# A Perceiver block on one core: another order of the first attention's tiles, the second attention's scores in one run of four row groups, and fewer filler matmuls

## The chip, the cores and the metric

The kernel runs on one NeuronCore of a Trainium2 chip. The metric is the device time of one execution in microseconds (us). The profiled execution comes with a trace, which has the engines TensorE (PE, and PEld for its weight loads), VectorE (DVE), ScalarE (ACT), GpSimd (POOL) and SyncE (SP, which issues DMAs).

## The reference

The input is x (256 tokens of 256 features) and a context of 4096 rows of 256. Three residual steps follow each other, everything in float32:

```python
def ln(x): return (x - mean(x)) / sqrt(var(x) + 1e-5)

q = ln(x)                                    # 1: attention over the context, one head
x = x + softmax(q @ ctx.T) @ ctx             #    256 x 4096 scores, not scaled

q, k, v = split(ln(x) @ w_attn.T, 3)         # 2: causal attention, 16 heads of 16, ALiBi
att = softmax(q_h @ k_h.T / 4 + slope_h * (j - i) if j <= i else -inf)
x = x + concat(att @ v_h) @ w_proj.T

s = (ln(x) @ Wg.T).T                         # 3: eight experts, each takes its 32 best tokens
top, idx = top_k(s, 32); w = softmax(top)
h = silu(xg @ W1.T) * (xg @ W3.T)            #    xg = ln(x)[idx], 512 hidden
x = x + scatter_add(idx, (h @ W2.T) * w)
```

## The kernel before, in words

Each engine runs a list of instructions written out by hand; semaphores tie the lists together, so an instruction that waits holds back all that stands behind it on its engine. The 256 tokens are two blocks of 128 (block 0 and block 1), one token per partition.

**First attention.** The context comes in eight chunks of 512 rows, once as keys (`ctx_t`) and once as values (`ctx_v`). Each chunk is split into a high and a low part: ACT rounds (`split_k` L704, `split_v` L708), POOL subtracts (L401, L406; keys of chunks 0 and 1 on DVE). A score tile is one chunk by one block, six matmuls of 512 columns (L906 to L917); the last two need the low part of the keys. The list `TILES` (L36) sets the order of the 16 tiles: chunks 0 to 5 alternate between the blocks, then chunks 6 and 7 of block 0, then 6 and 7 of block 1. DVE copies each tile out and takes its maximum (`keep_scores`, L492); after block 0's last tile it makes the shift of the softmax (`shift_of`, L498 and L499), ACT takes the exponentials (L738), PE transposes them (`transpose_of`, L944), ACT and DVE split them again (L745, L504), and PE multiplies with the values (`values_of`, L956 to L960). `transpose_of(0)` stands on PE ahead of the last score tile. The values of block 0, then of block 1, follow without a break.

**Second attention.** Block 0 has four units of four heads, block 1 eight units of two heads (256 keys). For each unit DVE adds the bias and takes the row minimum (`bias_unit`, L552), ACT takes exponentials with their sum (`exp_heads`, L796), PE transposes (`transpose_unit`, L1029), DVE or ACT copies the transposed unit out of PSUM (L563; L809 for units 1, 3, 5 and 7 of block 1, `ACT_COPIES`), and PE multiplies with v for each group of four heads (`values_group`, L1048). The sums are inverted and spread on DVE (`spread_sums`, L568 and L569), transposed on PE (`sums_T`, L1056), copied (`take_sums`, L574) and multiplied in (`normalize_y`, L579). `project` (L1061) and `add_projected` (L584) make the new x. For block 1 the projections of q and k come in two halves of eight heads (`project_queries_and_keys_1`, L989 and L995). A head's scores contract over 32 rows only, so up to four row groups of the PE array can work beside each other. The first eight heads of block 1 are one run of eight matmuls over four row groups (L1015); they fill the PSUM banks 4 to 7. The second eight heads write the same banks, so each may only start once DVE has read the first: `more_scores(0)` does row groups 0 and 1 after bias 1, `more_scores(2)` row groups 2 and 3 after bias 3.

**Experts.** `norm_of_projected` gives mean and variance of each block, POOL the power -1/2 (L396) and then the normalised rows (L429). PE transposes x itself (L890), multiplies with the centred gate weights (`router_logits`, L1166; the centring on PE is L1138 and on DVE L644), DVE scales by the standard deviation (`scale_logits`, L594), PE transposes the logits (L1172), and DVE takes eight maxima in each of four rounds (L665, L667). PE runs matmuls of the identity on itself that nobody reads (`keep_warm`, L886): eight ahead of the transposes of block 1 and four in each round. Gather, up, down and scatter are matmuls (L1208 to L1250); the result leaves in two DMAs, one for each half of the columns (L362).

## Time and profile before

| what | value |
|---|---|
| time, median of 3 runs | 122.11 us |
| lowest and highest of them | 121.95 and 123.99 us |
| the profiled execution's own time | 121.29 us |
| its span in the trace | 119.3 us |
| around the span | 1.99 us |

All times of rows below count from the start of the span. In a timeline row the first number is the start in us, the second the duration; what stands in brackets is how long the engine had been idle just before, and who ended it.

### The profile page before, as it was taken

How to read it: one execution, taken by the hardware profiler on the slowest of the kernel's cores; microseconds unless marked ns; L12 is line 12 of the kernel's file. 1: busy time of each engine (PE TensorE's matmuls, PEld its weight loads, DVE VectorE, ACT ScalarE, POOL GpSimd, SP SyncE). 2: the span in 40 equal slices, each digit the busy share in tenths (PEclk: the TensorE clock that was granted, in tenths of full speed). 3: DMA queues.
4: the chain of work that ended last, by engine and by line, in shares of the span. 5: the costliest groups of instructions: out<-in, count | busy, mean ns of one | idle time of the engine just before them, and what ended most of it. 6: DMA issues, size and time to landing. Idle time of an engine off the chain costs nothing.

```text
span 119.3 us, 2387 instructions
## 1 busy us (share of the span) xinstructions
PE 107.4 (90%) x903; PEld 86.4 (72%) x903; DVE 61.4 (51%) x207; ACT 66.5 (56%) x148; POOL 44.7 (37%) x51
## 2 busy tenths in 40 slices
PE   4999959997999999999999789889979797999980
PEld 4877738885899999999999566568549596334760
DVE  0778424556552435821488756994944484022131
ACT  4364799872888898534299612978830423811200
POOL 7156299999999990100000120000142703000000
PEclk9999999999999999999999999999999999999999
DMA  2999999991099840000000589898900000000003
GB/s 89 297 371 420 415 411 411 408 401 33 5 352 486 384 192 0 0 3 0 5 0 0 176 352 522 352 516 363 516 30 0 0 0 0 5 0 0 5 0 88
DMA packets 4010, 22.69 MB, mean 190 GB/s; under 512 B 544, under 2 KB 1056, under 8 KB 3616
## 3 DMA queue, kind: packets, MB, share of 16 engines
q1 hardware_dynamic: 4000, 22.55, 47.5%
q8 instruction: 7, 0.11, 0.4%
q14 instruction: 3, 0.02, 0.1%
HBM read 22.29 MB, written 0.26 MB: 189 GB/s over the span
## 4 chain that ended last, share of the span: by engine, by line
PE 67%; DVE 9%; DMA 7%; ACT 5%; issue 3%; POOL 2%; SPq 2%; DVEq 0%; ACTq 0%
DMA v_raw<-ctx_v 7%; PE bank L956 7%; PE bank L960 6%; PE bank L958 6%; PE bank L944 6%; PE bank L1226 6%; PE bank L886 4%; PE bank L917 4%; PE bank L1241 3%; PE bank L1015 3%; PE bank L1029 2%; POOL k_lo L401 2%; PE bank L1250 2%; PE bank L1061 2%; DVE biased L552 2%
## 5 line engine op out<-in xcount | busy, mean ns | idle before, releaser
L396 POOL TENSOR_TENSOR rstd<-vareps,power 128x1 f32<-128x1 f32 x6 | 4.2, 707 | 45.2 <-DVE vareps L456 45.2
L956 PE MATMUL bank<-v_hi,p_hi 128*128 128x258 f32 x64 | 19.5, 304 | 0.0
L504 DVE TENSOR_TENSOR p_lo<-bank,p_hi 128x512 fp32r<-128x512 f32 x16 | 11.1, 691 | 14.6 <-ACT p_hi L745 14.4
L960 PE MATMUL bank<-v_hi,p_lo 128*128 128x258 f32 x64 | 18.1, 283 | 0.0
L958 PE MATMUL bank<-v_lo,p_hi 128*128 128x256 f32 x64 | 18.0, 281 | 0.0
L406 POOL TENSOR_TENSOR v_lo<-v_raw,v_hi 128x1024 fp32r<-128x1024 f32 x8 | 17.3, 2214 | 0.0
L492 DVE TENSOR_SCALAR_CACHE_REDUCE sS<-bank 128x512 f32<-128x512 f32 x16 | 11.1, 692 | 10.4 <-PE bank L917 9.8
L401 POOL TENSOR_TENSOR k_lo<-k_raw,k_hi 128x1024 fp32r<-128x1024 f32 x6 | 14.3, 2407 | 4.8 <-ACT k_hi L704 4.8
L796 ACT ACTIVATE aprobs<-biased,nmax 128x128 f32<-128x128 f32 (+1 forms) x32 | 14.1, 445 | 3.0 <-DVE nmax L552 2.9
L738 ACT ACTIVATE sS<-sS,shift,rstd 128x512 f32<-128x512 f32 x16 | 12.4, 806 | 2.4 <-DVE shift L499 2.4
L745 ACT ACTIVATE p_hi<-bank 128x512 fp32r<-128x512 f32 x16 | 9.5, 595 | 6.9 <-PE bank L944 6.6
L956 PEld LDWEIGHTS bank<-v_hi,p_hi 128*128 128x128 f32 x64 | 12.1, 189 | 0.2 <-DVE p_lo L504 0.2
L958 PEld LDWEIGHTS bank<-v_lo,p_hi 128*128 128x128 f32 x64 | 12.2, 190 | 0.0
L960 PEld LDWEIGHTS bank<-v_hi,p_lo 128*128 128x128 f32 x64 | 12.1, 189 | 0.0
L886 PE MATMUL bank<-ident 128*128 128x128 f32 x62 | 9.5, 316 | 1.7 <-POOL ident L370 1.6
L552 DVE CUSTOM_DVE_ANT_0 biased<-bank,rel 128x128 f32<-128x128 f32 (+1 forms) x32 | 9.7, 353 | 2.2 <-PE bank L1015 2.2
L944 PE MATMUL bank<-ident,sS 128*128 128x128 f32 x64 | 9.7, 274 | 0.7 <-ACT sS L738 0.7
L708 ACT ACTIVATE v_hi<-v_raw 128x1024 fp32r<-128x1024 f32 x8 | 8.4, 1055 | 3.1 <-DMA v_raw<-ctx_v 3.1
L886 PEld LDWEIGHTS bank<-ident 128*128 128x128 f32 x62 | 8.8, 223 | 1.9 <-POOL ident L370 1.6
L917 PE MATMUL bank<-k_lo,q_hi 128*128 128x512 f32 x28 | 8.9, 398 | 1.2 <-POOL k_lo L401 1.2
L1029 PE MATMUL bank<-ident,aprobs 128*128 128x128 f32 x48 | 7.6, 280 | 1.1 <-ACT aprobs L796 1.1
L944 PEld LDWEIGHTS bank<-ident,sS 128*128 128x128 f32 x64 | 7.4, 140 | 1.5 <-ACT sS L738 1.1
(155 smaller groups left out, 197.2 us busy)
## 6 DMA issues: line engine op xcount, KB each, us to landing
wup_sb<-w_up SPq DMA_DIRECT2D x2, 4096.0 KB, 18.2
v_raw<-ctx_v SPq DMA_DIRECT2D x8, 512.0 KB, 8.5
wdn_sb<-w_down SPq DMA_DIRECT2D x1, 4096.0 KB, 12.9
k_raw<-ctx_t SPq DMA_DIRECT2D x7, 512.0 KB, 6.8
wqkv_sb<-w_qkv SPq DMA_DIRECT2D x1, 768.0 KB, 10.5
k_raw<-ctx_t SPq DMA_DIRECT2D x2, 256.0 KB, 3.6
x_sb<-x_in SPq DMA_DIRECT2D x1, 256.0 KB, 2.7
wproj_sb<-w_proj SPq DMA_DIRECT2D x1, 256.0 KB, 10.7
```

The costliest lines, as they stand in the source:

```text
L401: nc.gpsimd.tensor_tensor(k_lo[i % KBUF][:, :, :], k_raw[i % KBUF][:, :, :], k_hi[i % KBUF][:, :, :].bitcast(FP32), ALU.subtract).then_inc ...
L406: nc.gpsimd.tensor_tensor(v_lo[:, i], v_raw[:, i], v_hi[:, i, :, 0:C].bitcast(FP32), ALU.subtract).then_inc(v_lo_ready, 1)
L492: nc.vector.tensor_scalar(sS[b][:, i], s_bank[n % 4][:, :], 1.0, None, ALU.mult, ALU.max, accum_out=tilemax[:, b, i:i + 1]).then_inc(score ...
L552: last = nc.vector.tensor_tensor_reduce(out=biased[:, e % 3, s * keys:(s + 1) * keys], in0=as_bank[b][r][:, col:col + keys], in1=rel[:, m, ...
L738: nc.scalar.activation(sS[b][:, i], sS[b][:, i], ACT.Exp, bias=shift[:, b:b + 1], scale=rstd[:, b:b + 1]).then_inc(probs_ready[b], 1)
L796: last = nc.scalar.activation(aprobs[:, e % 3, s * keys:(s + 1) * keys], biased[:, e % 3, s * keys:(s + 1) * keys], ACT.Exp, bias=nmax[:, ...
L886: nc.tensor.matmul(bank[:, 0:P], ident[:, :], ident[:, :], start=True, stop=True)
L917: last = nc.tensor.matmul(bank, q_hi[:, k, cols], k_lo[j][:, k], start=False, stop=(k == KC - 1))
L944: last = nc.tensor.transpose(t_bank[n % 2][:, m * P:(m + 1) * P], sS[b][:, i, m * P:(m + 1) * P], ident[:, :])
L956: nc.tensor.matmul(o_bank[b][:, 0:VC], p_hi[:, n % 2, m], v_hi[:, i, m], start=(i == 0 and m == 0), stop=False)
L958: nc.tensor.matmul(o_bank[b][:, 0:C], p_hi[:, n % 2, m], v_lo[:, i, m], start=False, stop=False, skip_group_check=True)
L960: last = nc.tensor.matmul(o_bank[b][:, 0:VC], p_lo[:, n % 2, m], v_hi[:, i, m], start=False, stop=(i == NCH - 1 and m == NT - 1))
```

## The change

Eight things are done at once.

1. `TILES`: chunks 0 to 4 alternate; then chunks 5, 6, 7 of block 0, then 5, 6, 7 of block 1. DVE's shift of block 0 moves ahead by a tile.
2. ACT rounds the keys of chunk i ahead of the values of chunk i - 3, where it was behind them.
3. In block 1's first half, DVE copies the first half of the keys (`keys_1`) and ACT no longer does; PE transposes the normalised rows ahead of `sums_T(0, 0)`.
4. The scores of the second eight heads of block 1 are one run over four row groups, behind `transpose_unit(1, 2)` and a wait for bias 3. On DVE `take_sums(1, 0)`, `normalize_y(1, 0)` and the copy of unit 2 come ahead of bias 4.
5. The centring of the gate weights moves up on PE and DVE, to the end of block 0.
6. The last unit of block 1 is transposed by head into two banks; ACT copies one head, DVE the other. `values_group(3, 1)` becomes two runs of two heads. On DVE `add_projected(0)` moves behind bias 7, `norm_of_projected(0)` behind `take_sums(1, 1)`. ACT copies v of block 1 after unit 3 instead of unit 2.
7. The eight filler matmuls ahead of block 1's transposes are gone, and there are three in each round instead of four.
8. The second half of the result leaves in two DMAs, block 0 from SP and block 1 from ACT.

```diff
-TILES = [(i, b) for i in range(6) for b in range(TB)] + [(6, 0), (7, 0), (6, 1), (7, 1)]
+TILES = [(i, b) for i in range(NCH - 3) for b in range(TB)] + [(i, b) for b in range(TB) for i in range(NCH - 3, NCH)]
-WARM_BEFORE_NORM_2 = 8
-WARM_PER_ROUND = 4
+WARM_PER_ROUND = 3
-ACT_COPIES = (1, 3, 5, 7)
+ACT_COPIES = (1, 3, 5)
...
+        def last_unit_to(s):
+
+            heads, _ = heads_of(1, NU1 - 1)
+            g, j = heads[s] // 4, heads[s] % 4
+            return aprobsT[:, g % 2, j, 1:3], at_bank[1][1 - s][:, 0:2 * P].rearrange("p (m q) -> p m q", m=2)
...
+            sync.wait_ge(x_final, TB + 1)
+            sync.dma_start(out[:, 0, P:C], x_out[:, 0, P:C]).then_inc(out_stored, 16)
+            sync.wait_ge(out_stored, 16 * 3)
...
+            def keys_1():
+                dve.wait_ge(k_in_psum, 2)
+                nc.vector.tensor_copy(k_plain[:, 0, P:T], k1_ps[0]).then_inc(k_plain_ready, 1)
...
-                dve.wait_ge(ascores_ready[b], 1 if b == 0 or n < 4 else 2 + (n - 4) // 2)
+                dve.wait_ge(ascores_ready[b], 1 if b == 0 or n < 4 else 2)
...
             bias_unit(1, 3)
-            bias_unit(1, 4)
             take_sums(1, 0)
             normalize_y(1, 0)
             copy_transposed(1, 2, aprobsT1_dve)
+            bias_unit(1, 4)
             bias_unit(1, 5)
             spread_sums(0, 1)
-            add_projected(0)
...
             bias_and_copy(6, 4)
             bias_unit(1, 7)
+            add_projected(0)
+            take_sums(0, 1)
+            normalize_y(0, 1)
+            copy_transposed(1, 6, aprobsT1_dve)
+            spread_sums(1, 1)
+            dve.wait_ge(last_head1_in_psum, 1)
+            nc.vector.tensor_copy(*last_unit_to(1)).then_inc(last_head1_ready, 1)
+            take_sums(1, 1)
             norm_of_projected(0)
...
+            nc.vector.tensor_tensor(wg_centred[:, :, :], wg_mean_ps.unsqueeze(1).to_broadcast([P, KC, E]),
+                                    wg_sb[:, :, :], ALU.add).then_inc(wg_ready, 1)
             spread_sums(0, 0)
             copy_transposed(0, 2, aprobsT0_ready)
             odd_queries_1(0)
+            keys_1()
             copy_transposed(0, 3, aprobsT0_ready)
...
             for i in range(3, NCH):
+                split_k(i)
                 split_v(i - 3)
-                split_k(i)
...
+            scalar.wait_ge(x_final, 2 * TB)
+            scalar.dma_start(out[:, 1, P:C], x_out[:, 1, P:C]).then_inc(out_stored, 16)
...
             values_group(0, 0)
+            for k in range(KC):
+                last = nc.tensor.matmul(wg_mean_ps, centre[:, :], wg_sb[:, k], start=(k == 0), stop=(k == KC - 1))
             transpose_unit(0, 2)
             values_group(1, 0)
-            sums_T(0, 0)
             pe.wait_ge(xn1_ready, 2)
             rows_T(ln1_ps, 1, xn1T_in_psum)
+            sums_T(0, 0)
...
             transpose_unit(1, 2)
-            more_scores(2)
+            queries_ready(3)
+
+            pe.wait_ge(biased_ready, unit_no(1, 3) + 1)
+            for u in range(2):
+                for r in range(4):
+                    last = head_scores(1, 1, u, r)
+            last.then_inc(ascores_ready[1], 1)
             transpose_unit(1, 3)
...
+            pe.wait_ge(aprobs_ready, NU0 + NU1)
+            pe.wait_ge(aprobsT1_act, copies_before(5)[1])
+            last_head_T(0, last_head0_in_psum)
+            pe.wait_ge(aprobsT1_dve, copies_before(6)[0])
+            last_head_T(1, last_head1_in_psum)
...
+            values_of_heads(range(2))
+            pe.wait_ge(last_head0_ready, 1)
+            pe.wait_ge(last_head1_ready, 1)
+            values_of_heads(range(2, 4)).then_inc(y_in_psum[1], 1)
             rows_T(ln2_ps, 0, x2T_in_psum, rows=x_sb)
-            values_group(3, 1)
             project(1, 1)
...
             router_logits(0)
-            keep_warm(banks[6], WARM_BEFORE_NORM_2)
             pe.wait_ge(x2_ready, 2)
```

The first place is ACT while the context loads. `k_hi` and `v_hi` are the rounded keys and values of one chunk; the number behind a name is its buffer. Before:

```order
L704 ACTIVATE k_hi_105<-k_raw_95 128x1024
L728 ACTIVATE rel<-rel 128x256
L708 ACTIVATE v_hi<-v_raw 128x4x256
L704 ACTIVATE k_hi_106<-k_raw_96 128x1024
L708 ACTIVATE v_hi<-v_raw 128x4x256
L704 ACTIVATE k_hi_107<-k_raw_97 128x1024
```

And after, on the same engine from the same instruction on:

```order
L722 ACTIVATE k_hi_105<-k_raw_95 128x1024
L746 ACTIVATE rel<-rel 128x256
L722 ACTIVATE k_hi_106<-k_raw_96 128x1024
L726 ACTIVATE v_hi<-v_raw 128x4x256
L722 ACTIVATE k_hi_107<-k_raw_97 128x1024
```

The keys of chunk 3 no longer stand behind the values of chunk 0.

The second place is PE in block 1 of the second attention, from `transpose_unit(1, 0)` on. The rows with `aprobs` are transposed units, `k_plain,qM` the scores, `wqkv_sb` the values' projection, `wproj_sb` the output projection. Before:

```order
L1029 MATMUL bank<-ident,aprobs 128x128 x4
L1015 MATMUL bank<-k_plain,qM 128x256 x4
L1029 MATMUL bank<-ident,aprobs 128x128 x4
L1001 MATMUL bank<-wqkv_sb,xnT 128x256 x2
L1029 MATMUL bank<-ident,aprobs 128x128 x4
L1015 MATMUL bank<-k_plain,qM 128x256 x4
L1029 MATMUL bank<-ident,aprobs 128x128 x4
L1138 MATMUL bank<-wg_sb,centre 128x8 x2
L1061 MATMUL bank<-wproj_sb,y_T 128x256 x2
L1029 MATMUL bank<-ident,aprobs 128x128 x4
L1048 MATMUL bank<-aprobsT,vpad 32x128 x8
```

And after:

```order
L1050 MATMUL bank<-ident,aprobs 128x128 x8
L1022 MATMUL bank<-wqkv_sb,xnT 128x256 x2
L1050 MATMUL bank<-ident,aprobs 128x128 x4
L1036 MATMUL bank<-k_plain,qM 128x256 x8
L1050 MATMUL bank<-ident,aprobs 128x128 x8
L1082 MATMUL bank<-wproj_sb,y_T 128x256 x2
L1069 MATMUL bank<-aprobsT,vpad 32x128 x8
```

The two runs of four scores became one of eight, two transposes later than the first of them; the projection now stands behind the transposes of units 3 and 4.

The third place is PE from block 1's last projection to the rounds (`x_sb` the new x, `logits` the router's). Before:

```order
L1061 MATMUL bank<-wproj_sb,y_T 128x256
L1166 MATMUL bank<-wg_centred,xnT 128x8 x2
L886 MATMUL bank<-ident 128x128 x8
L890 MATMUL bank<-ident,x_sb 128x128 x2
L1166 MATMUL bank<-wg_centred,xnT 128x8 x2
L1172 MATMUL bank<-ident,logits 8x128 x2
L886 MATMUL bank<-ident 128x128 x16
```

And after:

```order
L1082 MATMUL bank<-wproj_sb,y_T 128x256
L1209 MATMUL bank<-wg_centred,xnT 128x8 x2
L911 MATMUL bank<-ident,x_sb 128x128 x2
L1209 MATMUL bank<-wg_centred,xnT 128x8 x2
L1215 MATMUL bank<-ident,logits 8x128 x2
L907 MATMUL bank<-ident 128x128 x12
```

The eight matmuls of the identity between block 0's router and block 1's transposes are gone.

## Rows read from the trace of the kernel before

**Rows 1.** The page: TensorE's granted clock in 40 slices; the chain by engine.

```profile
PEclk9999999999999999999999999999999999999999
...
PE 67%; DVE 9%; DMA 7%; ACT 5%; issue 3%; POOL 2%; SPq 2%; DVEq 0%; ACTq 0%
```

**Rows 2.** Timeline, 12 to 22 us: key splits on ACT and POOL, PE.

```profile
12.78 1.06 ACT L708 ACTIVATE v_hi<-v_raw 128x1024 fp32r<-128x1024 f32 x1 [2.47 <-DMA v_raw<-ctx_v]
...
14.86 11.86 POOL L401 TENSOR_TENSOR k_lo<-k_raw,k_hi 128x1024 fp32r<-128x1024 f32 x5 [2.37 <-ACT k_hi L704]
...
17.30 0.73 PE L917 MATMUL bank<-k_lo,q_hi 128*128 128x512 f32 x2 [1.20 <-POOL k_lo L401]
...
21.74 1.06 ACT L704 ACTIVATE k_hi<-k_raw 128x1024 fp32r<-128x1024 f32 x1 [0.22 <-DMA k_raw<-ctx_t]
```

**Rows 3.** The chain that ended last, 27 to 32 us: start, length, what.

```profile
27.86 0.71 DVE sS L492 x2
...
29.91 0.66 PE bank L944 x4
...
31.98 0.44 PE bank L944 x4
```

**Rows 4.** Windows, 30 to 60 us: busy of PE, PEld, DVE, ACT, POOL; clock, DMA, GB/s.

```profile
30.00:60.00 30.00, 30.00 (x268) 29.09 (x269) 13.32 (x34) 19.82 (x34) 15.49 (x9) 1.00 0.35 142
```

**Rows 5.** Timeline, 68 to 84 us: second attention, block 1.

```profile
68.62 0.43 PE L1048 MATMUL bank<-aprobsT,vpad 128*32 128x128 f32 x8 [0.87 <-DVE aprobsT L563]
...
70.50 0.71 PE L989 MATMUL bank<-xnT,wqkv_sb 128*128 128x128 f32 x4
...
72.22 1.15 PE L1015 MATMUL bank<-k_plain,qM 32*128 32x256 f32 x16 [0.21 <-ACT k_plain L777]
...
73.44 0.43 DVE L552 CUSTOM_DVE_ANT_0 biased<-bank,rel 128x256 f32<-128x256 f32 x1 [0.87 <-PE bank L1015]
...
76.04 1.13 PE L1015 MATMUL bank<-k_plain,qM 32*128 32x256 f32 x8
...
80.41 0.50 ACT L796 ACTIVATE aprobs<-biased,nmax 128x256 f32<-128x256 f32 x1
...
83.68 0.69 DVE L563 COPY aprobsT<-bank 128x512 f32<-128x512 f32 x1
```

**Rows 6.** Timeline, 86 to 94 us: end of the attention, router.

```profile
87.06 0.23 DVE L569 COPY rwide<-rsum 128x128 f32<-128x128 f32 x1
...
89.10 0.29 DVE L579 TENSOR_TENSOR y_T<-bank,r_T 128x128 f32<-128x128 f32 x1 [1.03 <-PE bank L1048]
...
90.18 0.43 DVE L584 TENSOR_TENSOR x_sb<-bank,x_sb 128x256 f32<-128x256 f32 x1 [0.79 <-PE bank L1061]
...
90.34 2.03 PE L886 MATMUL bank<-ident 128*128 128x128 f32 x16
...
91.56 0.56 POOL L396 TENSOR_TENSOR rstd<-vareps,power 128x1 f32<-128x1 f32 x1 [3.79 <-DVE vareps L456]
...
92.21 0.38 PE L890 MATMUL bank<-ident,x_sb 128*128 128x128 f32 x2
...
93.72 0.22 DVE L594 TENSOR_SCALAR logits<-bank,rstd 128x8 f32<-128x8 f32 x1 [2.09 <-PE bank L1166]
```

**Rows 7.** Timeline, 97 to 99 us: the end of the fourth round.

```profile
97.72 0.40 DVE L667 MATCH_REPLACE8 work<-top,work 8x256 f32<-8x256 f32 x1
...
98.30 0.29 PE L1187 MATMUL bank<-ident,work 8*128 8x8 f32 x2
```

**Rows 8.** Timeline, 1 to 5 us: PE's first work.

```profile
1.57 3.35 PE L886 MATMUL bank<-ident 128*128 128x128 f32 x14 [1.57 <-POOL ident L370]
```

**Rows 9.** The chain that ended last, 99 to 107 us: gather, then up.

```profile
99.77 1.19 PE bank L1208 x8
...
101.46 5.29 PE bank L1226 x48
```

**Rows 10.** The page's DMA issues: count, KB each, us from issue to landing.

```profile
x_out_dram<-x_out SPq DMA_DIRECT2D x2, 128.0 KB, 2.2
```

More of the change, by code:

```diff
@@ L513, in _ @@
             shift_of(0)
-            keep_scores(LAST_TILE[0] + 1)
+            for n in range(LAST_TILE[0] + 1, LAST_TILE[1]):
+                keep_scores(n)
             lo_of(0)
@@ L775, in even_queries_and_keys_1 @@
                     q_even_ready, 1)
[L776 to L777 removed]
+                if m == 1:
+                    nc.scalar.activation(k_plain[:, 1, P:T], k1_ps[1], ACT.Copy).then_inc(k_plain_ready, 1)
             def copy_v(b):
@@ L837, in _ @@
                     even_queries_and_keys_1(1)
-                if n == 2:
-                    copy_v(1)
                 if n >= 1 and n - 1 in ACT_COPIES:
                     copy_transposed(n - 1)
-            copy_transposed(NU1 - 1)
+                if n == 3:
+                    copy_v(1)
+            scalar.wait_ge(last_head0_in_psum, 1)
+            nc.scalar.activation(*last_unit_to(0), ACT.Copy).then_inc(last_head0_ready, 1)
             for b in range(TB):
@@ L1112, in _ @@
             sums_T(1, 0)
-            def more_scores(r0):
-                pe.wait_ge(biased_ready, unit_no(1, r0 + 1) + 1)
-                for u in range(2):
-                    for r in (r0, r0 + 1):
-                        last = head_scores(1, 1, u, r)
-                last.then_inc(ascores_ready[1], 1)
             pe.wait_ge(aprobsT0_ready, NU0)
             transpose_unit(1, 0)
-            queries_ready(3)
-            more_scores(0)
             pe.wait_ge(y_T_ready[0], 1)
@@ L1130, in _ @@
             transpose_unit(1, 2)
-            more_scores(2)
+            queries_ready(3)
[4 more added lines that the diff above has]
+            last.then_inc(ascores_ready[1], 1)
             transpose_unit(1, 3)
             pe.wait_ge(vpad_ready, 2)
-            pe.wait_ge(wg_loaded, 16)
-            pe.wait_ge(centre_ready, 1)
-            for k in range(KC):
-                last = nc.tensor.matmul(wg_mean_ps, centre[:, :], wg_sb[:, k], start=(k == 0), stop=(k == KC - 1))
-            last.then_inc(wg_mean_in_psum, 1)
+            transpose_unit(1, 4)
             pe.wait_ge(wproj_loaded, 16)
```

46 lines of the change are left out of this document (27 added, 19 removed).

## The prediction

> **What bounds the kernel now.** I read the page first, then the chain that ended last, then the timeline where the chain leaves TensorE. [...] In the windows view PE is busy for all of 30 to 60 us [rows 4], so what ends before 30 us sooner moves all behind it as a whole. That leaves four places where the chain is something other than needed PE work, and the change touches all four.
>
> In the front stage POOL stood idle for 2.37 us ahead of the low keys of chunk 3 (14.86), because ACT had rounded these keys only behind the values of chunk 0, for which it waited 2.47 us (12.78); PE paid 1.20 us for it at 17.30 [rows 2]. At the stage's end PE waits for the exponentials: block 0's last tile ends at 27.86, its transpose runs at 29.91 [rows 3]. In block 1 of the second attention DVE, ACT and PE hand units to each other, and each waits now and then [rows 5]. Ahead of block 1's router DVE's new x is there at 90.18 + 0.43 = 90.61, yet PE transposes it at 92.21: from 90.34 on it works through eight filler matmuls, sixteen records of 2.03 us in all [rows 6]. Nobody reads those, and they are on the chain.
>
> **The change part by part.** I count in the times of the trace of before; what the front gains is taken off at the end.
>
> *Front (TILES, ACT's order).* ACT is idle ahead of 12.78, so the keys of chunk 3 are rounded there, and POOL goes on at 14.86 - 2.37 = 12.49, without that idle time. Then the loads decide: the keys of chunk 7 land at 21.74, where ACT had waited 0.22 us for them [rows 2]. The DMAs are issued behind tiles 1, 3 and 5, which do not move, so this landing does not move either. Their rounding takes 1.06, POOL's low part 2.37 (11.86 for five): ready at 25.2. POOL must be free at 22.8 for that: chunk 3 from 12.49, then three more behind ACT from about 15 on, with short waits for landings, end at 22.5. One score tile takes 31.98 - (29.91 + 0.66) = 1.41 us on PE [rows 3]. PE, 1.20 us ahead since tile 6, comes to the last two matmuls of chunk 7, block 0, near 24.5, waits some 0.8 for POOL, and the tile ends at about 25.75 instead of 27.86. Two tiles of block 1 follow, to 28.57. The exponentials need 29.91 - 27.86 = 2.05 us from a tile's end [rows 3], so they are ready at 27.8, and PE no longer waits. Transposes (0.44) and the last tile (1.41) lead to the second transposes at 30.42, against 31.98. Gain 1.55. All of it reaches the end, since PE has no hole from there to 60 us [rows 4] and POOL's low values begin 1.45 sooner too. Bounds: 0.9 if POOL comes 0.65 late to chunk 7, 1.6 at most, because the landing is seen.
>
> *First half of block 1.* The centring of the gate weights (two small matmuls) goes into PE's idle 0.87 us ahead of 68.62 [rows 5], so it costs nothing there; its DVE part sits ahead of the spread sums and delays them by some 0.1, which takes back part of the next gain. With `sums_T(0, 0)` behind the transposed rows, the projections start at about 70.2 instead of 70.50. DVE copies the first keys while ACT scales the even queries; PE had waited for ACT's copy of them up to 72.22 (0.21) [rows 5]. Together I put the first eight scores at 71.75. Gain so far 0.47; bias 0 starts at 72.97 instead of 73.44.
>
> *The one run of scores.* Eight scores over four row groups took 1.15, four over two row groups 1.13 [rows 5], so PE saves about 1.1 us. It does not come through. The run stands behind the transposes of unit 2 and the values' projection, starts near 78.25 and ends near 79.45. Only then can bias 4 begin; before, its scores were finished at 76.04 + 1.13 = 77.17 [rows 5]. DVE and ACT have work up to there (the sums, a normalisation, the copy of unit 2; units 2 and 3), then both wait: DVE 0.4, ACT about 1.1. Two bias steps of at most 0.43 (73.44) and the handover bring the exponentials of unit 4 to 80.28, against 80.41 [rows 5]. Behind them PE has unit 4's transposes, the projection and the first values in other order but of equal length, and DVE's copy of unit 4, which waits for these values, is at 83.6 against 83.68. Of the 0.47 about 0.1 is left.
>
> *The tail of block 1.* From here DVE has no wait: the copy (0.69) and two bias steps end near 84.9, since neighbours on DVE overlap by about a tenth. Behind it: the new x of block 0 (0.43), sums (0.29), normalised y (0.29), copy of unit 6 (0.69), spread sums (0.23, and 0.2 for the reciprocal), one head's copy (0.43, as the addition over 256 columns), sums (0.29), then mean and variance of block 0. These last three take the time from 90.61 to POOL's 91.56 less the handover, 0.85 [rows 6]. Sum 3.7: the last normalisation starts near 88.55, against 89.10. Splitting the last unit halves its copy of 0.69 and brings y in ahead of that (near 87.95), so the 0.85 of mean and variance, put ahead of the normalisation, costs about 0.6 there. Gain of the whole attention 0.6 (88.5 against 89.1). PE's new wait for x of block 0 ahead of `values_group(2, 1)` holds back only the last transposes, which wait for the last exponentials anyway. Bounds: a loss of 1.0 (the first rival) and a gain of 1.2 (mean and variance hidden).
>
> *Filler ahead of the router.* Without it PE transposes as soon as x is there. Then ACT's copy, two matmuls and the scaling follow as before: 93.72 - 92.21 = 1.51 from the transposes on [rows 6]. New x to transposes is 0.05 instead of 1.60. The standard deviation of block 1 ends at 91.56 + 0.56 = 92.12 and caps the gain: the scaling cannot be ahead of 92.17, 1.55 sooner. The transposes start 0.1 slower on an idle PE. Gain 1.4; bounds 1.2 and 1.55. The cover that is now thin is POOL's: mean and variance of block 0 now come at the end of the tail, and POOL's rows of block 0 stand ahead of the power of block 1, with about 0.5 us to spare.
>
> *Filler in the rounds.* DVE's fourth round ends at 97.72 + 0.40 = 98.12, PE's transposes start at 98.30 behind the last fillers [rows 7]. With three the fillers end first: 0.15 (0 to 0.2).
>
> *Store.* The last 128 KB took 2.2 us to land [rows 10]. Half of it leaves from ACT, at the same moment as before, the other half from SP one addition sooner. No row has a store of 64 KB or a DMA from ACT. I take 0.2, with 0.5 on either side of nothing as bounds: a first use of ACT's queue could cost as much as the smaller transfer saves.
>
> [...]
>
> Sum: 1.55 + 0.6 + 1.4 + 0.15 + 0.2 = 3.9 us. Against the profiled execution's own time (span 119.3 and 1.99 around it) that is 121.29 - 3.9 = 117.4. The median of the runs lies 0.82 above that execution; on its scale, which is the one that counts, 122.11 - 3.9 = 118.2.
>
> **The rivals.**
>
> *The one run of scores comes too late.* The scores for bias 4 are finished at 79.45 instead of 77.17, 2.3 later. DVE has 1.27 of work brought forward to put there (0.29 + 0.29 + 0.69). If it and ACT had no slack behind, the other 1.0 would go through to the last exponentials: a loss of 1.0 in place of the gain of 0.6. For it: both engines wait in front of bias 4. Against it: before, the exponentials of unit 4 started only at 80.41, over 3 us behind their scores, held by ACT's own queue [rows 5]. Time 118.2 + 1.6 = 119.8.
>
> [...]
>
> [...]
>
> *The front gives nothing.* The low keys of chunk 7, or the values' low parts, come late on POOL, and PE waits as long as before. Against it stands the 2.37 us of idle POOL. Time 118.2 + 1.55 = 119.8.
>
> **How the numbers follow.** A measurement of this kernel can tell about 2% from no change, that is 2.4 us: faster means below 119.67. The forecast, with all terms inside their bounds, has a chance of 0.72, the late scores 0.12, the clock 0.08, the front 0.08. The forecast lies on the faster side by over 2%, as do half of the late scores and a part of the front case: 0.80. The clock case lies around 2% above (124.55): 0.05 slower, 0.15 the same. The low end takes the upper bounds of store, front and attention, 118.2 - 1.5 = 116.7; the high end goes 0.6 past the two rivals at 119.8, to 120.4, and leaves the clock case out.
>
> **What would show it.** In the new profile POOL's low keys would follow each other from 10 us on, with PE's wait moved from tile 6 to the low keys of chunk 7 (some 0.8 us), and no wait ahead of the first transposes of exponentials. The second eight scores would be one group of sixteen records of about 1.15 us, DVE idle for some 0.4 ahead of bias 4. The transposes of block 1's x would come 0.05 us behind the addition. Wrong would be: matmuls of the identity at 0.24 us, or 512 columns of scores at twice their pace, behind 88 us; an idle DVE of over 1 us in bias 4 to 7; POOL's second power held by the first block's rows; a last DMA that lands later than 2.2 us.

## The result and the profile after

The changed kernel takes 120.11 us in the median of four runs (117.81 to 125.39), the kernel before 122.03 (121.65 to 123.99); by the medians the gain is 1.9 us. The ratio, which compares only the undisturbed executions of both, is 0.965, 95% interval 0.960 to 0.970, that is about 117.7 against 122.0. Forecast were 118.2 us, or 0.968. The profiled execution (span 120.4, own time 122.37) took some 4.5 us longer than 117.8, so what follows compares lengths of stages, and for the front stage also takes a kernel that has the same one.

The page, clock row and chain by engine [rows 1]:

```profile
PEclk9999999999999999999999999999999959999999
...
PE 74%; DVE 12%; DMA 4%; ACT 4%; issue 3%; SPq 1%; POOL 0%; DVEq 0%
```

One slice of the clock row is new, a 5 at about 97 us. DVE's share of the chain grew from 9% to 12%, and the timeline of the front stage shows by what:

```profile
9.87 10.35 POOL L411 TENSOR_TENSOR k_lo<-k_raw,k_hi 128x1024 fp32r<-128x1024 f32 x4 [2.65 <-ACT k_hi L722]
...
9.96 5.63 DVE L485 TENSOR_TENSOR k_lo<-k_raw,k_hi 128x512 fp32r<-128x512 f32 x2
```

DVE's two subtractions for chunk 1 took 5.63 us, in the profile of before 1.29 (from 8.77 on). They began 0.09 behind POOL's first, and POOL now has the next chunk at once. All of the front stage is late by this. How it looks otherwise is seen in the experiment that changes only DVE's and POOL's order at the end of the second attention (L411, L723 and L966 are the lines L411, L722 and L965 of the changed kernel), by its timeline [rows 2, 3]:

```profile
10.11 7.21 POOL L411 TENSOR_TENSOR k_lo<-k_raw,k_hi 128x1024 fp32r<-128x1024 f32 x3 [2.40 <-ACT k_hi L723]
...
20.36 4.96 POOL L411 TENSOR_TENSOR k_lo<-k_raw,k_hi 128x1024 fp32r<-128x1024 f32 x2 [0.16 <-ACT k_hi L723]
...
21.77 1.06 ACT L723 ACTIVATE k_hi<-k_raw 128x1024 fp32r<-128x1024 f32 x1 [0.55 <-DMA k_raw<-ctx_t]
...
25.37 0.73 PE L939 MATMUL bank<-k_lo,q_hi 128*128 128x512 f32 x2 [0.89 <-POOL k_lo L411]
28.74 0.60 PE L966 MATMUL bank<-ident,sS 128*128 128x128 f32 x4
30.58 0.60 PE L966 MATMUL bank<-ident,sS 128*128 128x128 f32 x4
```

ACT starts on the last keys, just landed, at 21.77, POOL is through with them at 25.32, PE waits 0.89 for them, and no wait is left ahead of the transposes. From 30 to 60 us PE is busy throughout, as before; this is the windows view of the changed kernel [rows 4] (window, its length, then busy time of PE, PEld, DVE, ACT and POOL, the granted clock, DMA). The same view has the clock behind 96 us:

```profile
30.00:60.00 30.00, 30.00 (x235) 28.76 (x234) 14.51 (x33) 20.11 (x33) 16.11 (x9) 1.00 0.35 142
...
95.00:96.00 1.00, 0.70 (x7) 0.51 (x5) 0.90 (x3) 0.27 (x1) 0.70 (x1) 1.00 0.00 0
96.00:97.00 1.00, 0.94 (x4) 0.94 (x5) 0.90 (x4) 0.92 (x3) 0.55 (x1) 0.56 0.00 0
97.00:98.00 1.00, 1.00 (x7) 1.00 (x6) 0.93 (x4) 0.00 (x0) 0.72 (x1) 0.50 0.00 0
...
100.00:101.00 1.00, 0.61 (x7) 0.43 (x7) 0.38 (x2) 0.00 (x0) 0.00 (x0) 1.00 0.00 0
```

The second attention [rows 5, 6]: the timeline of DVE, ACT and PE of the changed kernel. Its first row, the end of the first attention (in the kernel before at 66.41), is the point from which the table below counts:

```profile
69.20 0.17 DVE L537 RECIPROCAL rdenom<-bank 128x1 f32<-128x1 f32 x1 [0.55 <-PE bank L981]
...
80.95 1.15 PE L1036 MATMUL bank<-k_plain,qM 32*128 32x256 f32 x16
...
82.17 0.42 DVE L567 CUSTOM_DVE_ANT_0 biased<-bank,rel 128x256 f32<-128x256 f32 x1 [0.41 <-PE bank L1036]
...
82.98 0.51 ACT L814 ACTIVATE aprobs<-biased,nmax 128x256 f32<-128x256 f32 x1 [1.15 <-DVE nmax L567]
...
84.17 0.63 PE L1050 MATMUL bank<-ident,aprobs 128*128 128x128 f32 x4 [1.48 <-issue]
...
86.38 0.69 DVE L578 COPY aprobsT<-bank 128x512 f32<-128x512 f32 x1 [1.68 <-PE bank L1069]
...
91.36 0.28 DVE L594 TENSOR_TENSOR y_T<-bank,r_T 128x128 f32<-128x128 f32 x1
```

The run of eight scores, the waits of DVE (0.41) and ACT (1.15) ahead of unit 4, and behind them a wait of 1.48 on PE and of 1.68 on DVE. From the addition on [rows 6, 7]:

```profile
92.43 0.42 DVE L599 TENSOR_TENSOR x_sb<-bank,x_sb 128x256 f32<-128x256 f32 x1 [0.79 <-PE bank L1082]
...
92.91 0.44 PE L911 MATMUL bank<-ident,x_sb 128*128 128x128 f32 x2 [0.17 <-DVE x_sb L599]
...
94.48 0.23 DVE L609 TENSOR_SCALAR logits<-bank,rstd 128x8 f32<-128x8 f32 x1 [0.60 <-PE bank L1209]
...
96.06 3.90 PE L907 MATMUL bank<-ident 128*128 128x128 f32 x18 [0.36 <-DVE work L685]
...
98.49 0.40 DVE L685 MATCH_REPLACE8 work<-top,work 8x256 f32<-8x256 f32 x1
...
99.89 0.29 PE L1229 MATMUL bank<-ident,work 8*128 8x8 f32 x2
```

DVE's fourth round ends at 98.89, but PE transposes at 99.89: eighteen filler records took 3.90 us, 0.22 each, and stood in the way. POOL was free 0.40 us ahead of block 1's power, where the prediction had about 0.5 to spare; the power ends at 94.37, and the scaling (94.48) waited for PE. Up has its old pace again in the chain [rows 9], and the DMA view shows the store in its new pieces [rows 10]:

```profile
103.05 5.29 PE bank L1268 x48
```

```profile
x_out_dram<-x_out SPq DMA_DIRECT2D x1, 128.0 KB, 2.2
x_out_dram<-x_out SPq DMA_DIRECT2D x1, 64.0 KB, 1.6
x_out_dram<-x_out ACTq DMA_DIRECT2D x1, 64.0 KB, 1.6
```

The profiles of all kernels by stage, in us; the experiments behind the first two rows follow below. "Front" runs from ACT's rounding of the last keys (21.74 before) to PE's second transposes of exponentials (31.82, the row behind the table), which takes the landing out; "attention" from the reciprocal of the first attention's block 1 (L537) to block 1's addition (L599); "router" on to the scaling of block 1's logits (L609); "rounds" on to DVE's mark of the taken tokens (L692); "end" from the last pair of additions (L715) to the end of the span, which is known to a tenth only, so that this column is good to 0.05. The two stretches between these stages are the same in all profiles (34.5 to 34.6 us behind "front", 17.6 ahead of "end", and 19.0 there without filler in the rounds). In "changed", "changed, again", "store from SP" and "one run earlier" DVE's two subtractions are slow as above; there the last keys can land later too (ACT's rounding of them is at 23.77 in "changed" and 26.27 in "one run earlier"; 21.2 to 22.7 in the others with the change), which "front" leaves out.

| kernel | front | attention | router | rounds | end |
|---|---|---|---|---|---|
| before | 10.08 | 23.77 | 3.54 | 4.91 | 3.04 |
| changed | 10.86 | 23.23 | 2.05 | 5.74 | 2.54 |
| changed, again | 10.52 | 23.23 | 2.04 | 5.29 | 2.52 |
| ACT order undone | 10.24 | 23.23 | 2.04 | 4.78 | 2.59 |
| TILES undone | 8.70 | 23.23 | 2.04 | 5.39 | 2.54 |
| POOL behind DVE | 9.14 | 23.23 | 2.05 | 4.78 | 2.51 |
| scores in two runs | 8.81 | 22.00 | 2.04 | 5.18 | 2.57 |
| eight fillers back | 8.81 | 23.23 | 3.54 | 4.78 | 2.54 |
| no filler in rounds | 8.79 | 23.24 | 2.04 | 4.94 | 2.49 |
| mean and variance later | 8.81 | 22.93 | 2.04 | 5.27 | 2.56 |
| store from SP | 10.31 | 23.24 | 2.04 | 5.72 | 2.71 |
| one run earlier | 10.73 | 25.95 | 2.18 | 4.88 | 2.56 |
| and bias 4 first | 8.80 | 23.16 | 2.05 | 5.67 | 2.57 |
| together | 9.60 | 21.69 | 2.04 | 4.79 | 2.55 |

```profile
31.82 0.60 PE L944 MATMUL bank<-ident,sS 128*128 128x128 f32 x4
```

### The profile page after: what moved, and what is told of

Its sections match the earlier page's. It is cut to its first block, busy times and chain, and to the rows that moved or that the text cites. A ratio compares the mean times of both kernels' runs of the same rounds, so it can differ in the third digit from the quotient of the medians.

```text
span 120.4 us, 2341 instructions
## 1 busy us (share of the span) xinstructions
PE 107.2 (89%) x879; PEld 86.0 (71%) x879; DVE 66.5 (55%) x209; ACT 66.3 (55%) x147; POOL 45.1 (37%) x51
## 4 chain that ended last, share of the span: by engine, by line
PE 74%; DVE 12%; DMA 4%; ACT 4%; issue 3%; SPq 1%; POOL 0%; DVEq 0%
PE bank L977 7%; PE bank L981 6%; PE bank L979 6%; PE bank L965 6%; PE bank L1268 6%; PE bank L938 5%; DVE k_lo L485 5%; DMA k_raw<-ctx_t 4%; PE bank L907 3%; PE bank L1283 3%; PE bank L1036 3%; PE bank L1050 3%; PE bank L931 3%; ACT aprobs L814 3%; PE bank L928 3%
## 5 line engine op out<-in xcount | busy, mean ns | idle before, releaser
L406 POOL TENSOR_TENSOR rstd<-vareps,power 128x1 f32<-128x1 f32 x6 | 3.7, 618 | 46.9 <-DVE vareps L466 46.9
L411 POOL TENSOR_TENSOR k_lo<-k_raw,k_hi 128x1024 fp32r<-128x1024 f32 x6 | 15.2, 2553 | 4.9 <-ACT k_hi L722 4.9
L907 PE MATMUL bank<-ident 128*128 128x128 f32 x38 | 8.1, 396 | 1.9 <-POOL ident L380 1.6
L965 PE MATMUL bank<-ident,sS 128*128 128x128 f32 x64 | 9.6, 273 | 0.0
L1050 PE MATMUL bank<-ident,aprobs 128*128 128x128 f32 x44 | 6.8, 278 | 2.7 <-issue 1.5
L907 PEld LDWEIGHTS bank<-ident 128*128 128x128 f32 x38 | 7.5, 302 | 2.1 <-POOL ident L380 1.6
L722 ACT ACTIVATE k_hi<-k_raw 128x1024 fp32r<-128x1024 f32 x6 | 6.3, 1056 | 4.3 <-DMA k_raw<-ctx_t 4.2
```

Of the source, the lines that this page charges most:

```text
L411: nc.gpsimd.tensor_tensor(k_lo[i % KBUF][:, :, :], k_raw[i % KBUF][:, :, :], k_hi[i % KBUF][:, :, :].bitcast(FP32), ALU.subtract).then_inc ...
L907: nc.tensor.matmul(bank[:, 0:P], ident[:, :], ident[:, :], start=True, stop=True)
L965: last = nc.tensor.transpose(t_bank[n % 2][:, m * P:(m + 1) * P], sS[b][:, i, m * P:(m + 1) * P], ident[:, :])
```

## Experiments

The changed kernel, ACT's order, TILES and the eight fillers were timed beside each other.

**The changed kernel again.** Nothing is edited.

> The changed kernel as it is, for a second profile and more timings. By the step sums: front 1.55, attention 0.6, filler ahead of the router 1.4, store 0.2 to 0.5, and a loss of about 1.0 in the rounds (in the first profile the granted clock fell to 0.50 there, and the fourth round ended at 98.89 while PE's transposes of it started at 99.89). That sums to 2.75 to 3.05 us, yet the measured gain is near 4.2 us (3.5%). So the front must have given about 2.5 instead of 1.55 (theory one: the second transposes of exponentials start near 29.4), or another part more than I gave it (theory two: they start near 30.4 and the end is still near 115.3).

119.16 us in the median of eight (117.59 to 125.24), ratio 0.970 (0.965 to 0.974). The gain is there again, with a wider scatter than that of the kernel before (120.59 to 123.69 in 13 runs). By the medians of all runs, 119.16 against 121.77, the gain is 2.6 us. In its profile DVE's two subtractions took 3.49 us and the second transposes start at 32.91, so it does not decide between the two theories; what is left of the gain beside the stages is taken up below.

**ACT's order undone.**

```diff
             for i in range(3, NCH):
-                split_k(i)
                 split_v(i - 3)
+                split_k(i)
```

> Changed kernel, ACT's order of key and value splits as before, TILES as changed. My theory: POOL idles again ahead of chunk 3, the low keys of chunk 7 are ready only at 26.7, tile 12 ends at 27.3 and the second transposes start near 31.9: 1.5 us slower than the changed kernel, which is all that the front gave by my sum. Rival: the gain is that of the tile order (shift and exponentials one tile earlier), and this costs 0.3 us or less.

119.6 us, ratio 0.981 (0.978 to 0.985), 1.2% or 1.4 us more than the changed kernel beside it. The timeline has before's front back:

```profile
15.24 11.84 POOL L411 TENSOR_TENSOR k_lo<-k_raw,k_hi 128x1024 fp32r<-128x1024 f32 x5 [2.19 <-ACT k_hi L722]
...
17.68 0.74 PE L938 MATMUL bank<-k_lo,q_hi 128*128 128x512 f32 x2 [0.92 <-POOL k_lo L411]
...
32.35 0.60 PE L965 MATMUL bank<-ident,sS 128*128 128x128 f32 x4
```

POOL idles 2.19 ahead of chunk 3 again, and the front length is 10.24 (before 10.08). So the order on ACT makes the whole gain of the front, and the new order of the tiles without it gives nothing.

**TILES undone.**

```diff
-TILES = [(i, b) for i in range(NCH - 3) for b in range(TB)] + [(i, b) for b in range(TB) for i in range(NCH - 3, NCH)]
+TILES = [(i, b) for i in range(6) for b in range(TB)] + [(6, 0), (7, 0), (6, 1), (7, 1)]
```

> Changed kernel, TILES as before, ACT's order as changed. My theory: POOL has the low keys at 25.2, block 0's last tile then ends at 26.4, the exponentials are ready at 28.45 and the second transposes start at 30.5: within 0.1 to 0.2 us of the changed kernel. Rival (the tile order gives the gain): 0.7 to 1.4 us slower.

118.2 us, ratio 0.969 (0.964 to 0.974): as the changed kernel. The timeline:

```profile
28.38 0.65 PE L965 MATMUL bank<-ident,sS 128*128 128x128 f32 x4 [0.68 <-ACT sS L756]
30.27 0.60 PE L965 MATMUL bank<-ident,sS 128*128 128x128 f32 x4
```

PE now goes through block 0's last tile without a wait for POOL, and its wait for the exponentials is back (0.68), since only one tile of block 1 covers them instead of two. The front length is 8.70 against 8.81: the new tile order swaps a wait for the exponentials (0.68) for a wait for POOL (0.89), and gains nothing.

**POOL's first keys behind DVE's.** A wait in POOL ahead of its first key chunk.

```diff
+            pool.wait_ge(k_lo_halves, 2 * KC)
```

> Changed kernel, with POOL's first key split waiting until DVE has done its own four. Theory: the profile of the result shows two DVE subtractions of 128x512 in 5.63 us beside a POOL that subtracts without a break (before: 1.29 for two), so the two engines get in each other's way where POOL no longer idles, and the second transposes come 2.75 us late. Then here the pair takes 1.3 us in every profile, the longest timing is below 119.5 and the median falls from 119.2 to about 117.7. Rival (the landing of the first keys sets both): DVE's pair is as long, or the timings spread as far, 117.5 to 125.

118.68 us, 117.94 to 119.4 in six runs, ratio 0.976 (0.972 to 0.981): the longest run is as expected, the median of 117.7 did not come. POOL and DVE in the timeline:

```profile
11.26 7.13 POOL L411 TENSOR_TENSOR k_lo<-k_raw,k_hi 128x1024 fp32r<-128x1024 f32 x3 [4.07 <-DVE k_lo L486]
```

```profile
9.89 1.29 DVE L486 TENSOR_TENSOR k_lo<-k_raw,k_hi 128x512 fp32r<-128x512 f32 x2
```

DVE's pair is 1.29 although it starts as late as in the changed kernel (9.96). The longest run is 119.4 instead of 125.24; the front pays some 0.33 (9.14), with the granted clock at 0.50 from 9 to 12 us in this profile, so that what the later start of POOL costs is not separated here. Over all fourteen profiles the pair took 1.29 in ten, 3.47 and 3.49 in two, 5.58 and 5.63 in two, and the time went with which engine began: where DVE's second subtraction was under way before POOL's first (the pair from 8.75, POOL from 9.53, for one) DVE lost nothing, behind POOL it took 2.87 and 2.89 instead of 0.68, so it was late by 2.2, near one POOL subtraction of 2.4, and where both stood behind POOL each took 2.8 to 2.9. POOL pays too: its two subtractions beside the slow pair of the changed kernel took 2.81 and 2.86 instead of 2.41. What makes the two engines wait for each other is not shown.

**The second eight scores in two runs.** Four after bias 1 and four after bias 3 as in the kernel before, with bias 4 ahead of the sums on DVE; the rest as changed.

```diff
             bias_unit(1, 3)
+            bias_unit(1, 4)
             take_sums(1, 0)
             normalize_y(1, 0)
             copy_transposed(1, 2, aprobsT1_dve)
-            bias_unit(1, 4)
...
             transpose_unit(1, 0)
+            queries_ready(3)
+            more_scores(0)
...
             transpose_unit(1, 2)
...
-            last.then_inc(ascores_ready[1], 1)
+            more_scores(2)
```

> Changed kernel, with the second eight heads' scores in two runs of two row groups again, and bias 4 ahead of the sums on DVE; all else as changed. Read from the end of the first attention's block 1 (DVE's rdenom) to the new x of block 1 (DVE's second addition), which was 23.77 before and 23.23 in each profile of the changed kernel. My theory: the one run saves PE 1.1 us but nothing at the end, because bias 4 waits for it: here 22.9 to 23.3. Rival (the PE time of the scores counts): 23.7 or more.

116.13 us (115.94 and 116.33), ratio 0.956 (0.950 to 0.961). Theory and rival both missed: the attention takes 22.00, 1.23 less than with the one run. The first rows are PE's, the others DVE's:

```profile
73.64 1.13 PE L1036 MATMUL bank<-k_plain,qM 32*128 32x256 f32 x8
...
77.65 1.29 PE L1050 MATMUL bank<-ident,aprobs 128*128 128x128 f32 x8
```

```profile
74.86 0.41 DVE L567 CUSTOM_DVE_ANT_0 biased<-bank,rel 128x256 f32<-128x256 f32 x1
...
80.52 0.69 DVE L578 COPY aprobsT<-bank 128x512 f32<-128x512 f32 x1 [1.33 <-PE bank L1069]
```

The first four scores stand where PE otherwise waits 0.77 for the exponentials of unit 1, so they put off the transposes of unit 1 by only 0.23 (1.62 instead of 1.39 behind those of unit 0). Bias 4 follows the reciprocal (64.58) by 10.28 instead of 12.97, PE transposes units 3 and 4 without the wait of 1.48, and the copy of unit 4 comes 15.94 behind the reciprocal instead of 17.18. All of this 1.24 reaches the addition. The two runs and the place of bias 4 were changed together, so the 1.23 is the price of both.

**The one run earlier on PE.** It stands right behind the transposes of unit 1, ahead of the values' projection and unit 2.

```diff
-            project_values(1)
-            transpose_unit(1, 2)
             queries_ready(3)
...
             last.then_inc(ascores_ready[1], 1)
+            project_values(1)
+            transpose_unit(1, 2)
```

> The changed kernel with the one run of eight scores placed right behind the transposes of unit 1, ahead of the values' projection and of the transposes of unit 2; the wait for bias 3 stays. Two runs of four scores instead of one of eight gave 22.00 us for the stretch from the first spread reciprocal to block 1's addition, against 23.23 with the one run. Theory A, the place of the run on PE costs it (it stands behind the projection and unit 2, bias 4 waits for it): from its earlier place the run starts when bias 3 is done, bias 4 is 0.4 to 0.7 sooner and the stretch is 22.6 to 22.9. Theory B, the wait of all eight scores for bias 3 costs all of it wherever the run stands: 23.1 to 23.3, since the projection and unit 2's transposes are then late by what the scores are sooner. Theory C, the order of DVE's work around bias 4 is all of it: 23.23.

All three theories missed: 126.84 us in one run, the attention 25.95. (The first spread reciprocal of this expectation, and of three others below, is the reciprocal L537 of the table.) DVE's timeline:

```profile
85.47 0.69 DVE L578 COPY aprobsT<-bank 128x512 f32<-128x512 f32 x1 [2.30 <-PE bank L1050]
```

On DVE the copy of unit 2 stands ahead of bias 4, and unit 2 now came behind the run: bias 4 was 1.5 later, not sooner. The granted clock also fell to 0.76 between 90 and 95 us, so not all of the 2.7 is this wait; and DVE's key pair took 5.58 in this run. It does not speak on the one run itself.

**The same, with bias 4 ahead of that copy.**

```diff
-            copy_transposed(1, 2, aprobsT1_dve)
             bias_unit(1, 4)
+            copy_transposed(1, 2, aprobsT1_dve)
```

> The run before, with the one run of eight scores right behind the transposes of unit 1, gave 25.95 us from the first spread reciprocal to block 1's addition: on DVE the copy of unit 2 stands ahead of bias 4, and unit 2's transposes now stood behind the run, so DVE idled 2.30 us ahead of that copy. Here DVE does bias 4 ahead of the copy of unit 2; nothing else changes. Theory A, the place in the two lists is what costs, not the run of four row groups: the run starts 0.15 behind bias 3, bias 4 stands 12.40 behind the reciprocal instead of 12.97, and the stretch is 22.5 to 22.8 (23.23 with the run behind unit 2, 22.00 with two runs of four scores). Theory B, the wait of all eight scores for bias 3 eats it: bias 4 comes sooner, but the values' projection and unit 2's transposes, now behind it, hold up the rest, and the stretch is 23.1 or more. If it were 22.0, the one run would cost nothing in itself.

118.39 us (two runs), attention 23.16: theory B. Rows of DVE and of ACT:

```profile
77.82 0.42 DVE L567 CUSTOM_DVE_ANT_0 biased<-bank,rel 128x256 f32<-128x256 f32 x1 [0.82 <-PE bank L1036]
```

```profile
78.86 0.38 ACT L801 ACTIVATE vpad<-bank 128x256 f32<-128x256 f32 x1 [1.09 <-PE bank L1022]
79.14 0.50 ACT L814 ACTIVATE aprobs<-biased,nmax 128x256 f32<-128x256 f32 x1
```

Bias 4 is 12.41 behind the reciprocal (65.41), as expected, 0.56 sooner. But on ACT the copy of the values stands ahead of the exponentials of unit 4, and their projection now waited behind the run: the exponentials start 13.73 behind the reciprocal, in the changed kernel 13.78. All eight scores need bias 3; whatever is queued behind that wait is late in place of bias 4. In this place the one run gives 0.07 of the 1.23 back.

**Mean and variance of block 0 behind the last normalisation.** POOL makes both powers ahead of its rows.

```diff
-            norm_of_projected(0)
             normalize_y(1, 1)
+            norm_of_projected(0)
```

> The changed kernel with mean and variance of block 0 (norm_of_projected(0)) put behind the last normalisation instead of ahead of it, and POOL makes both powers before it makes the normalised rows. In all profiles of the changed kernel so far it is 23.23 us from the first spread reciprocal of the second attention's block 0 of the stage to block 1's addition (23.77 before). Theory of the prediction: mean and variance stand ahead of the last normalisation and cost 0.6 there; so the stretch becomes 22.65 and the scaling of block 1's router logits starts about 0.55 sooner. Rival: PE's last values, not DVE, release the normalisation; then the stretch stays at 23.23. Second rival: mean and variance of block 0, now later, push block 1's standard deviation past the router's matmuls; then the stretch is shorter but the scaling does not start sooner.

117.56 us in one run; the attention is 22.93, and the router unchanged. DVE:

```profile
87.01 0.29 DVE L595 TENSOR_TENSOR y_T<-bank,r_T 128x128 f32<-128x128 f32 x1 [0.48 <-PE bank L1185]
```

0.30 of the expected 0.55 came in the attention. DVE now waits 0.48 for PE's last values: the first theory and its rival each had half. The second rival did not come: block 1's scaling follows the addition by 2.04 as before.

**The eight fillers ahead of block 1's transposes back.**

```diff
+WARM_BEFORE_NORM_2 = 8
...
+            keep_warm(banks[6], WARM_BEFORE_NORM_2)
```

> Changed kernel with the eight filler matmuls ahead of block 1's transposes put back, three per round kept. My theory of the chain: the transposes of block 1's x start 1.4 us later. If these fillers also held the clock up through the rounds, 1.0 us comes back there: 0.4 us slower in all, granted clock 1.00 throughout. Rival: the clock falls in the rounds all the same (three instead of four is what lets it fall), and it is 1.4 us slower.

119.59 us, ratio 0.986 (0.981 to 0.991), 1.6% or some 2 us more than the changed kernel beside it, where the theory had 0.4 and the rival 1.4. The router takes 3.54 again, as in the kernel before [rows 6]:

```profile
89.17 2.03 PE L908 MATMUL bank<-ident 128*128 128x128 f32 x16
...
94.13 2.85 PE L908 MATMUL bank<-ident 128*128 128x128 f32 x18 [0.36 <-DVE work L686]
```

So they cost 1.50. They also kept something: here the granted clock stays at 1.00 (in four of the six runs; in one of the eight of the changed kernel beside them), the eighteen records in the rounds take 2.85 instead of 3.90, and the rounds 4.78. The theory was right on the clock. By the stages the difference would be 0.5 to 1.1; why the times differ by more is not shown.

**No filler in the rounds.**

```diff
-WARM_PER_ROUND = 3
+WARM_PER_ROUND = 0
```

> Changed kernel without any filler in the rounds. Where the clock had fallen to 0.50 in the rounds, three fillers per round at half pace ended 1 us behind the fourth round. Theory one (the fillers are then only in the way): PE's transposes of the work tile follow the fourth round by 0.2, and the clock is back at 1.00 before the up projection: 0.5 to 1.0 us faster than the changed kernel's usual run. Theory two (they are what brings the clock back): the clock stays at 0.50 into gather and up, and the end is 1.5 to 4 us later.

119.91 us, ratio 0.987 (0.981 to 0.993). PE in the timeline, and the windows:

```profile
95.18 0.35 PE L1229 MATMUL bank<-ident,work 8*128 8x8 f32 x2 [4.00 <-DVE work L685]
```

```profile
94.00:98.00 4.00, 2.16 (x13) 2.04 (x14) 2.02 (x8) 1.10 (x4) 1.19 (x2) 0.50 0.00 0
98.00:100.00 2.00, 2.00 (x12) 1.42 (x15) 0.42 (x1) 0.73 (x2) 0.00 (x0) 0.51 0.00 0
100.00:102.00 2.00, 2.00 (x24) 0.57 (x20) 0.00 (x0) 1.81 (x3) 0.00 (x0) 1.00 0.03 8
```

PE stood idle for 4.00 us ahead of 95.18 (the 4.00 of the windows' first row is its length), and its granted clock was 0.50 to 0.52 from 94 to 100 us. This is the second theory at its low end. The rounds are no longer held up by fillers (4.94), but from the taken tokens to the first up matmul it is 3.98 instead of 2.75. The three fillers in each round earn their place even where the clock falls on them.

**Both last DMAs from SP.**

```diff
+            sync.wait_ge(x_final, 2 * TB)
+            sync.dma_start(out[:, 1, P:C], x_out[:, 1, P:C]).then_inc(out_stored, 16)
...
-            scalar.wait_ge(x_final, 2 * TB)
-            scalar.dma_start(out[:, 1, P:C], x_out[:, 1, P:C]).then_inc(out_stored, 16)
```

> Changed kernel, the last two stores of 64 KB both from SP. From the start of DVE's last pair of additions to the end of the span it was 3.04 before and 2.5 in the changed kernel. Theory one (the smaller, simpler transfer is what lands sooner: 1.6 us against 2.2): 2.5 to 2.65 here too. Theory two (issuing from two engines side by side gives the half microsecond): 2.9 or more.

One run, 119.6 us, with DVE's key pair at 3.47, so the total says nothing on the store. The end takes 2.71, between the two theories, instead of about 2.54, and 3.04 before. So some 0.3 of the 0.5 comes from the smaller transfer (1.6 instead of 2.2 to land), and some 0.2 from ACT's queue, since SP issues its second DMA only behind its first, 0.72 us behind the start of the last additions (115.61 after 114.89) instead of 0.54 from ACT (113.70 after 113.16).

**What the runs point to, together.** Scores in two runs, mean and variance later, POOL behind DVE in the front, and one filler matmul behind each of the two transposes of rows ahead of the router:

```diff
             rows_T(ln2_ps, 0, x2T_in_psum, rows=x_sb)
+            keep_warm(banks[7], 1)
...
             rows_T(ln2_ps, 1, x2T_in_psum, rows=x_sb)
+            keep_warm(banks[7], 1)
```

> The changed kernel with what the runs so far point to: the second eight scores in two runs of four again with bias 4 ahead of the sums of unit group 0, mean and variance of block 0 behind the last normalisation, POOL's first key split behind DVE's two, and one filler matmul behind each of the two transposes of rows ahead of the router. Expected: the stretch from the first spread reciprocal to block 1's addition 21.4 us (22.00 less 0.6), DVE's two key subtractions 1.29 together, TensorE's granted clock at 1.00 through the rounds, 115 to 115.8 us in the median and no run above 117. Rival: the two fillers do not keep the clock up, and it falls in the rounds as in the version with two runs of scores alone (five rounds' worth of 5.18 us instead of 4.78): then about 115.8 to 116.3. Second rival: with mean and variance later the router of block 1 waits for its standard deviation: 0.3 to 0.5 more.

115.97 us in the median of six, 115.59 to 116.97, ratio 0.954 (0.950 to 0.958): faster than both kernels, with little scatter, and a little above the expected 115 to 115.8. The attention takes 21.69 (expected 21.4; the later mean and variance give 0.31 of 0.6 again), router 2.04, rounds 4.79. The granted clock is 0.998 or more in all six runs (0.980 and 0.985 in the two of the scores alone). PE's timeline:

```profile
86.91 0.39 PE L909 MATMUL bank<-ident 128*128 128x128 f32 x2
...
88.64 0.39 PE L909 MATMUL bank<-ident 128*128 128x128 f32 x2
...
91.51 2.85 PE L909 MATMUL bank<-ident 128*128 128x128 f32 x18 [0.36 <-DVE work L687]
```

The two lie in waits that PE has anyway, so they cost nothing. But the front length is 9.60: POOL ran six key chunks without a break, from 11.81 to 26.11, so its late start is not made up: 0.8 more than the 8.81 of the other profiles. Against the two runs of scores alone (116.13, two runs) the difference is not settled.

## Why the prediction was right, point by point

Forecast were 3.9 us; the ratios give about 4.3 (0.035 of 122.0) and, in the repeat, 3.7 (0.030 of 121.8). The single terms are right within 0.3, but for the rounds:

- *Front, 1.55.* Measured 1.27 (10.08 against 8.81, the same in five profiles with this front). Landing, POOL's end and PE's wait came as worked out [rows 2]: 21.77, 25.32 and 0.89 against 21.74, 25.2 and 0.8. The second transposes came at 30.58, forecast 30.42. Of the missing 0.28 some 0.16 is in the reading of before: the working took 31.98 from the chain for the second transposes, which start at 31.82. The working gave the credit to both edits; it belongs to ACT's order alone. What the working did not have is that DVE's two subtractions meet POOL's: in the kernel before POOL had a single chunk there and then idled 2.37, now the next one follows at once. That costs up to 4.3 us on DVE in some executions, and the longest runs (125.39 and 125.24) are gone where POOL waits for DVE. In the medians of all runs, a gain of 1.9 and 2.6, this cost counts.
- *Attention, 0.6.* Measured 0.54, in every profile with this order. Step by step from the reciprocal: bias 4 at 12.97 against 13.04 forecast, the exponentials of unit 4 at 13.78 against 13.87, the copy of unit 4 at 17.18 against 17.19, the last normalisation at 22.16 against 22.14. The step that failed is the price of the one run. "Of the 0.47 about 0.1 is left" put it at 0.37; it is 1.23 with the order on DVE that goes with it, because without the two the attention gains 1.77 and not about 1.0. Which of the other edits of this stage made the 1.77 was not tested. And "costs about 0.6 there" for mean and variance: it is 0.30, PE's last values are late next.
- *Filler ahead of the router, 1.4.* Measured 1.50 in every profile without them but one (1.36 in "one run earlier"). On the idle PE the transposes took 0.44 instead of 0.38.
- *Filler in the rounds, 0.15.* Measured 0.13 where the clock stayed (4.91 against 4.78). With three fillers in each round and the clock down it is a loss of 0.27 to 0.83 (in one profile the rounds took 4.88). The working had the fillers at the pace of before; this step failed.
- *Store, 0.2.* Measured 0.5, its upper bound, some 0.3 of it from the size of the transfer (1.6 us to land instead of 2.2), the other 0.2 from the issue, which came sooner by 0.18 (0.72 against 0.54).

Added up, the measured terms are 1.27 + 0.54 + 1.50 + 0.5 = 3.8, and less the loss in the rounds 3.0 to 3.5. What the ratios give beyond that, 0.2 to 1.3 us, is in no stage. The one profiled execution of the kernel before took 121.29, 0.7 less than the 122.0, so its stages may be short by as much; this stays open, and by that much the agreement of the number is luck. The low end of the range does not follow from its bounds either: store, front and attention add 0.3 + 0.05 + 0.6 = 0.95, which gives 117.25 and not 116.7.

Of the signs of being wrong that the prediction names two came: identity matmuls of 0.22 us behind 96 us (its 0.24 is 3.35 by 14 [rows 8]), and an idle DVE of 1.68 ahead of the copy of unit 4. The second is none, since DVE idled about as long there before:

```profile
82.57 0.42 DVE L584 TENSOR_TENSOR x_sb<-bank,x_sb 128x256 f32<-128x256 f32 x1 [1.56 <-PE bank L1061]
```

The rivals. *The one run too late:* the mechanism is real; the price is 1.23 by comparison with two runs. It did not show in the total because other steps of the attention gained 1.77 beside it. *The clock:* TensorE's granted clock fell in the rounds in nine of the thirteen profiles taken with the change (in one of the nine also ahead of them), and was given a chance of 0.08. The prediction puts this case at 124.55, over 6 us above its forecast; no run shows a loss of that size by the clock. With fillers in the rounds the clock was back before up, whose 48 matmuls took 5.29 as before. From the scaling of the logits to the last additions the fall cost 0.1 to 1.0 (22.4 with the clock up, 22.5 to 23.4 with it down, three fillers in each round in all of these). In three profiles it was also down for some 3 us in the front stage. With more filler ahead of the rounds it stayed up more often: at 1.00 in four of six runs with the eight fillers back, at 0.998 or more in six of six with everything together, at 1.00 in one of eight of the changed kernel. It varies between executions of one kernel: with ACT's order undone the profiled one had 1.00 and the other five 0.971 to 0.985. What decides it where PE's list ahead of the rounds is the same, is open. *The front gives nothing:* no.

## What to carry to other kernels

A merged run inherits the latest of its members' waits, and everything queued behind it on its engine waits with it; where a part of it fits into a wait that is there anyway, look whether two pieces are cheaper than one (here by 1.23 us, with the order on DVE that goes with it). Filler that is still running when needed work behind it is ready costs the difference (here 1.50 of its 2.03 us); filler in a wait that cannot be moved cost nothing here (0.39 twice, the router 2.04 with it and without), and the rounds took 4.79 with the clock up where, with three fillers in each, they took 4.88 to 5.74 with it down. Where an edit closes a gap on POOL, look which subtraction on DVE used to slip through that gap (here a pair of 1.29 that took up to 5.63).

## What was not expected of the hardware

- DVE's subtraction of 128x512 (`k_lo` from `k_raw` and `k_hi`) took 0.68 where it began ahead of POOL's, and 2.8 to 2.9 where POOL's (2.4) began first: two took 1.29, about 3.5 or about 5.6 us.
- The granted clock of the changed kernel fell for some 4 us and came back: 1.00, then 0.56 and 0.50 behind 96 us, and 1.00 again from 100 us on. Filler at the lower level (0.22 each instead of 0.16 in the same rounds at 1.00) then delayed the needed work behind it by 1.0.
- 64 KB took 1.6 us to land where 128 KB took 2.2, and the first DMA from ACT's queue took the same 1.6 as one of that size from SP.
